# Distances batch by batch into the skewed table, and the first batch placed, normalised and rotated alone

### What does this kernel compute?

```python
D = sqrt(max(aa + bb - 2.0 * (a @ b.T), 0.0))       # a: ctx (120, 256), b: layernorm(x) (256, 256)
R[i, j] = D[i, j] + min(R[i-1, j], R[i, j-1], R[i-1, j-1])
i_idx, j_idx, valid = backtrack(R)                  # from the last corner to (0, 0)
expanded = zeros((256, 256)).at[j_idx].add(a[i_idx] * valid[:, None])
x = x + expanded
n = layernorm(x)
h = n + attention(rms_norm(n, norm1_w), Wq, Wk, Wv, Wo)   # rope on the input, 16 heads, 4 groups
out = n_and_attention + moe(rms_norm(h, norm2_w), ...)    # top 2 of 8 experts
```

### What does the change do?

The distances: the moments of each batch are taken as it lands, ScalarE takes the deviation and the square root batch by batch, and the squared norms of the normalised rows come from the variance (`bb`), by a small matmul with the identity, instead of a squared copy and ones. There is no DRAM tensor between: GpSimd fills `DS` in SBUF with the large number and each chunk of each batch is copied from `dd` into its partition by a DMA of its own, three chunks of a batch issued by SyncE and five by GpSimd, 64 in all. The loads of the weights are issued behind them.

Behind the walk: the batches are placed and normalised in three groups, batch 0 alone, batches 1 to 3, and 4 to 7. The inverse deviations are made on ScalarE by Ln and Exp. The matmuls of batches 6 and 7, their addition and the statistics of the third group stand between the `qkv1` and `qt0` steps of the first batch's preparation. `rope(0)` needs the first group alone, and the first fetches of expert weights stand behind `rope(1)`. The last batch's router matmuls are narrower.

```diff
+        EARLY = 6
+        JOINT = [(0, 1), (1, 4), (4, 8)]
+
+        def joint(b):
+            return [k for k, (lo, hi) in enumerate(JOINT) if lo <= b < hi][0]
...
+            sp.wait_ge(s_cst, 1)
+            sp.dma_start(rcost[:, PADR - 1, 0:CW], bigt[0:B, 0:CW]).then_inc(s_fill, 16)
+            sp.wait_ge(s_ds, 1)
+            for b in range(B):
+                sp.wait_ge(s_dist, b + 1)
+                for c in range(NC - SW, NC):
+                    lane = LANES * b + NC - 1 - c
+                    sp.dma_start(DS[lane:lane + 1, c:c + T1, :], dd[:, b, c * CW:(c + 1) * CW]).then_inc(s_dst, 16)
...
-            for i in range(4):
-                sp.dma_start(dsk.rearrange("t p k -> t (p k)")[:, i * 1024:(i + 1) * 1024], bigt[:, :]).then_inc(s_fill, 16)
-            sp.dma_start(rcost[:, PADR - 1, 0:CW], bigt[0:B, 0:CW]).then_inc(s_fill, 16)
-            sp.wait_ge(s_fill, 80)
-            sp.wait_ge(s_dist, 1)
-            for b in range(B):
-                dst = bass.AP(dsk.tensor, b * LANES * CW + (NC - 1) * CW,
-                              [[P * CW, T1], [(P - 1) * CW, NC], [1, CW]])
-                sp.dma_start(dst, dd[:, b, :].rearrange("i (c k) -> i c k", c=NC)).then_inc(s_dst, 16)
-            sp.wait_ge(s_dst, 128)
-            for i in range(4):
-                n = SLOTS // 4
-                sp.dma_start(DS[:, i * n:(i + 1) * n, :],
-                             dsk[i * n:(i + 1) * n].rearrange("t p k -> p t k")).then_inc(s_dld[i], 16)
...
+            pool.memset(DS[:, :, :], BIG).then_inc(s_ds, 1)
...
+            pool.wait_ge(s_ds, 1)
+            for b in range(B):
+                pool.wait_ge(s_dist, b + 1)
+                for c in range(NC - SW):
+                    lane = LANES * b + NC - 1 - c
+                    pool.dma_start(DS[lane:lane + 1, c:c + T1, :], dd[:, b, c * CW:(c + 1) * CW]).then_inc(s_dsp, 16)
+            pool.memset(KZ[:, :, :, :].bitcast(fp32), 0.0).then_inc(s_kz, 1)
...
+                pool.wait_ge(s_r2, joint(b) + 1)
...
-            pool.wait_ge(s_x1, 2 * B)
-            pool.wait_ge(s_bT, 1)
             pool.wait_ge(s_r2, 1)
-            fetch(0)
-            fetch(1)
+            rope(0)
             pool.memset(V[:, :, :, :], 0.0).then_inc(s_vz, 1)
-            rope(0)
             for b in range(B + 1):
                 if b + 1 < B:
                     rope(b + 1)
                 if b == 0:
+                    pool.wait_ge(s_x1, 2 * B)
+                    pool.wait_ge(s_bT, 1)
+                    fetch(0)
+                    fetch(1)
                     high(0)
                     low(0)
...
-            act.wait_ge(s_var, 1)
-            act.activation(sd[:, :], mv[:, :, 1], ACT.Sqrt, bias=eps5[:, :]).then_inc(s_sd, 1)
+
+            def deviation(b):
+                act.wait_ge(s_var, b + 1)
+                act.activation(sd[:, 2 * b:2 * b + 2], mv[:, 2 * b:2 * b + 2, 1], ACT.Sqrt, bias=eps5[:, :]).then_inc(s_sd, 1)
+
+            def distance(b):
+                act.wait_ge(s_d2, b + 1)
+                act.activation(dd[:, b, :], dd[:, b, :], ACT.Sqrt).then_inc(s_dist, 1)
+
+            deviation(0)
             for b in range(B):
                 q = b % 2
+                if b + 1 < B:
+                    deviation(b + 1)
                 act.wait_ge(s_x[b], 32)
                 if b:
                     act.wait_ge(s_aa, b)
@@ -675,10 +702,11 @@
                 act.wait_ge(s_lnp, b + 1)
                 if b >= 2:
                     act.wait_ge(s_d2p, b - 1)
-                act.activation(lnT[:, q], flat(pT[q]), ACT.Copy)
-                act.activation(sqT[:, q], flat(pT[q]), ACT.Square).then_inc(s_lnT, 1)
-            act.wait_ge(s_d2, B)
-            act.activation(dd[:, :, :], dd[:, :, :], ACT.Sqrt).then_inc(s_dist, 1)
+                act.activation(lnT[:, q], flat(pT[q]), ACT.Copy).then_inc(s_lnT, 1)
+                if b >= 2:
+                    distance(b - 2)
+            distance(B - 2)
+            distance(B - 1)
...
-            act.wait_ge(s_st2, 1)
-            act.activation(sd[:, :], mv[:, :, 1], ACT.Sqrt, bias=eps5[:, :]).then_inc(s_sq2, 1)
+            act.preload_act_table_set("natural_log_exp_and_others")
+
+            def deviations(k):
+                lo, hi = 2 * JOINT[k][0], 2 * JOINT[k][1]
+                act.wait_ge(s_st2, 2 * k + 1)
+                link(act.activation(sd[:, lo:hi], mv[:, lo:hi, 1], ACT.Ln, bias=eps5[:, :]))
+                act.activation(rs[:, lo:hi], sd[:, lo:hi], ACT.Exp, scale=-0.5).then_inc(s_sq2, 1)
+                act.wait_ge(s_st2, 2 * k + 2)
+                link(act.activation(lnm[:, lo:hi], ms[:, lo:hi], ACT.Ln, bias=eps6[:, :]))
+                act.activation(r2[:, lo:hi], lnm[:, lo:hi], ACT.Exp, scale=-0.5).then_inc(s_sq2, 1)
+
             act.wait_ge(s_padrow, 3)
-            act.wait_ge(s_st2, 2)
-            act.activation(sd[:, :], ms[:, :], ACT.Sqrt, bias=eps6[:, :]).then_inc(s_sq2, 1)
-            act.preload_act_table_set("natural_log_exp_and_others")
+            deviations(0)
+            deviations(1)
...
                 prep(name, 0)
+                if name == "qkv1":
+                    deviations(2)
+            act.wait_ge(s_x1, 2 * B)
+            act.dma_start(b3b[:, :, :], A["b3"].partition_broadcast(P)).then_inc(s_b, 16)
...
-                    last = pe.matmul(o, ones[:, 0:T1], sqT[:, q, c * S:(c + 1) * S], start=False, stop=(c == 1))
+                for u in range(2):
+                    last = pe.matmul(o[:, u * P:(u + 1) * P], bb[:, 2 * b + u:2 * b + u + 1].to_broadcast([P, T1]), ident[:, :],
+                                     start=False, stop=(u == 1))
...
-                pe.wait_ge(s_ln, 2 * b + 2)
                 pe.wait_ge(s_x[b], 32)
                 if b >= 2:
                     pe.wait_ge(s_lnT, b - 1)
                     pe.wait_ge(s_cT, b - 1)
                 for c in range(2):
+                    last = pe.transpose(pC[q][:, c, 0:T1], C[:, b, c * P:(c + 1) * P], ident[0:T1, 0:T1])
+                last.then_inc(s_cp, 1)
+                pe.wait_ge(s_ln, 2 * b + 2)
+                for c in range(2):
                     for u in range(2):
-                        pe.transpose(pT[q][:, c, u * P:(u + 1) * P], LN[:, b % 2, u, c * P:(c + 1) * P], ident[:, :])
-                for c in range(2):
-                    last = pe.transpose(pC[q][:, c, 0:T1], C[:, b, c * P:(c + 1) * P], ident[0:T1, 0:T1])
+                        last = pe.transpose(pT[q][:, c, u * P:(u + 1) * P], LN[:, b % 2, u, c * P:(c + 1) * P], ident[:, :])
                 last.then_inc(s_lnp, 1)
...
-            for b in range(B):
+            def placed(b):
                 q = b % 2
                 pe.wait_ge(s_pm, b + 1)
                 if b >= 2:
                     pe.wait_ge(s_x1, 2 * (b - 1))
                 for u in range(2):
-                    last = pe.matmul(pT[q][:, u, :], Pm[:, b, u * P:(u + 1) * P], C[:, b, :], start=True, stop=True)
+                    last = pe.matmul(XP[q][:, u, :], Pm[:, b, u * P:(u + 1) * P], C[:, b, :], start=True, stop=True)
                 last.then_inc(s_xp, 1)

-
+            for b in range(EARLY):
+                placed(b)
...
-                            last = pe.matmul(m[:, 0, u * P:(u + 1) * P], hT[:, c, u * P:(u + 1) * P], wide(wr[:, c, :]),
+                            w, n = (wide(wr[:, c, :]), P) if b < B - 1 else (wr[:, c, :], NE)
+                            last = pe.matmul(m[:, 0, u * P:u * P + n], hT[:, c, u * P:(u + 1) * P], w,
...
-                    copies = P // ((n + 1) * NE)
+                    copies = P // ((n + 1) * NE) if b < B - 1 else 1
...
-            for b in range(B):
+            def moments(b):
                 dve.wait_ge(s_x[b], 32)
                 for u in (2 * b, 2 * b + 1):
                     last = dve.bn_stats(st[:, u, :], X[:, u, :])
-            link(last)
-            for u in range(NT):
-                last = dve.bn_aggr(mv[:, u, :], st[:, u, :])
-            last.then_inc(s_var, 1)
-            dve.wait_ge(s_sd, 1)
-            link(dve.reciprocal(rs[:, :], sd[:, :]))
+                link(last)
+                for u in (2 * b, 2 * b + 1):
+                    last = dve.bn_aggr(mv[:, u, :], st[:, u, :])
+                last.then_inc(s_var, 1)
+
+            def d2(b):
+                q = b % 2
+                dve.wait_ge(s_d2p, b + 1)
+                dve.wait_ge(s_aa, b + 1)
+                dve.tensor_scalar(dd[:, b, :], pD[q][0:T1, 0, :], aa[:, b:b + 1], 0.0, ALU.add, ALU.max).then_inc(s_d2, 1)
+
+            moments(0)
+            for b in range(B):
+                q, two = b % 2, slice(2 * b, 2 * b + 2)
+                if b + 1 < B:
+                    moments(b + 1)
+                dve.wait_ge(s_cp, b + 1)
+                if b >= 2:
+                    dve.wait_ge(s_d2p, b - 1)
+                dve.tensor_scalar(cT2[:, q].rearrange("p (c i) -> p c i", c=2), pC[q][:, :, 0:T1], -2.0, None, ALU.mult).then_inc(s_cT, 1)
```

(153 more changed lines are left out.)

19 lines of the change are left out of this document (4 added, 15 removed).

### What does the profiler show before the change?

The page is one execution under the profiler, slowest core; times in us unless marked ns, Lnnn a source line. Parts: engine busy times, 40 slices in busy tenths (PEclk is TensorE's granted clock), DMA queues, the critical chain, the costliest instruction groups (busy, mean ns, idle before and its releaser), DMA issues. The chain is left out here.

```text
span 947.2 us, 16072 instructions
## 1 busy us (share of the span) xinstructions
PE 642.6 (68%) x5046; PEld 578.1 (61%) x5046; DVE 535.4 (57%) x1767; ACT 341.4 (36%) x1113; POOL 334.5 (35%) x390
## 2 busy tenths in 40 slices
PE   0710000052788888887875299799999799999994
PEld 0510000031576667666764299799999799999994
DVE  4328887983767676767765235445544444444542
ACT  1310000001466776767764133233333233333331
POOL 4000000006823143333032428846747822325431
PEclk9965555575779999989999599899999899999998
DMA  8153110003710010010011366969397951221221
GB/s 230 42 88 63 29 30 15 14 0 133 222 46 13 12 37 22 12 46 12 12 46 46 108 181 188 289 138 283 76 259 211 275 120 22 35 32 30 67 31 17
DMA packets 84235, 83.68 MB, mean 88 GB/s; under 512 B 43368, under 2 KB 72272, under 8 KB 84048
## 3 DMA queue, kind: packets, MB, share of 16 engines
q0 software_dynamic: 26880, 60.11, 22.8%
q1 hardware_dynamic: 52432, 21.26, 9.8%
q10 hardware_dynamic: 4864, 1.60, 0.7%
HBM read 64.51 MB, written 18.38 MB: 88 GB/s over the span
## 5 line engine op out<-in xcount | busy, mean ns | idle before, releaser
L1054 PE MATMUL bank<-KZ,wsplit 128*128 128x256 f32 x1920 | 255.3, 287 | 15.3 <-POOL wsplit L578 13.8
L1054 PEld LDWEIGHTS bank<-KZ,wsplit 128*128 128x128 f32 x1920 | 242.7, 194 | 17.2 <-issue 17.2
L1428 DVE SCALAR_TENSOR_TENSOR bank<-bank,b2T,X 128x256 f32<-128x256 f32 x160 | 78.9, 493 | 190.1 <-ACT X L826 190.1
L826 ACT ACTIVATE X<-bank,b1T 128x256 f32<-128x256 f32 x160 | 75.8, 474 | 254.7 <-PE bank L1054 252.8
L1069 PE MATMUL bank<-wsplit,QT 128*128 128x256 f32 x960 | 140.8, 286 | 8.2 <-DVE QT L1413 6.0
L1069 PEld LDWEIGHTS bank<-wsplit,QT 128*128 128x128 f32 x960 | 123.5, 188 | 16.9 <-DVE QT L1413 10.1
L993 PE MATMUL bank<-ident,attention 128*128 128x128 f32 x384 | 69.7, 293 | 38.2 <-ACT attention L789 19.8
L867 PE MATMUL bank<-CE,rowin 8*120 8x15 f32 x2 | 0.6, 366 | 136.6 <-DVE align L1164 136.6
L558 POOL DMA_DIRECT2D raw<-in_W x24 | 19.7, 820 | 202.6 <-DVE r L1212 196.4
L982 PE MATMUL bank<-KZ,QT 128*128 128x128 f32 (+1 forms) x256 | 82.6, 347 | 4.7 <-ACT KZ L748 4.7
L867 PEld LDWEIGHTS bank<-CE,rowin 8*120 8x120 f32 x2 | 0.5, 293 | 137.0 <-DVE align L1164 137.0
(11 more groups left out here) (228 smaller groups left out, 1162.3 us busy)
## 6 DMA issues: line engine op xcount, KB each, us to landing
raw<-in_W POOLq DMA_DIRECT2D x24, 1024.0 KB, 6.6
wsplit<-in_W POOLq DMA_DIRECT2D x24, 1024.0 KB, 9.3
X<-expert_rows SPq DMA_DIRECT2D x21, 256.0 KB, 2.7
expert_rows<-padrow SPq DMA_DIRECT2D x8, 260.0 KB, 2.5
X<-in_x SPq DMA_DIRECT2D x8, 256.0 KB, 4.9
dist_skewed<-align SPq DMA_DIRECT2D x4, 512.0 KB
align<-dist_skewed SPq DMA_DIRECT2D x4, 512.0 KB, 6.8
out<-X SPq DMA_DIRECT2D x8, 256.0 KB, 2.1
```

Of the source, the lines that this page charges most:

```text
L826: act.activation(silu[:, f % 2, :], HB[f % 3][:, 0, :], ACT.Silu, bias=b1T[:, e, f:f + 1]).then_inc(s_silu, 1)
L1054: last = pe.matmul(HB[f % 3][:, j, :], w[:, c, o], x[:, c, :], start=(c == 0 and k == 0), stop=(c == 1 and k == 2))
L1428: dve.scalar_tensor_tensor(HB[f % 3][:, 0, :], HB[f % 3][:, 1, :], b2T[:, e, f:f + 1], silu[:, f % 2, :], ALU.add, ALU.mult).then_inc(s_hb, 1)
```

### What were the times without the change?

| | before |
|---|---|
| time, median of 3 runs | 947.19 us (943.9 to 947.59) |
| the profiled execution, time / span | 948.97 us / 947.2 us |
| busy: PE, PEld, DVE, ACT, POOL (us) | 642.6, 578.1, 535.4, 341.4, 334.5 |
| granted clock of TensorE, mean | 0.864 |
| first slot of the walk starts on VectorE | 68.30 us |
| GpSimd starts to rotate batch 0 | 223.32 us |
| first scores on TensorE | 245.62 us |

### What was predicted before the run?

Up to the first scores the kernel was taken as one chain with TensorE idle, so the starts of the first slot and first scores count. Savings of 18 + 8, near 26 us, gave 921 us, range 911 to 933.

### What happened to the run time?

Faster: a run takes 3.3% less time than it did.

| | before | after |
|---|---|---|
| time, median | 947.39 us (943.9 to 949.78, 4 runs) | 917.31 us (915.93 to 919.06, 4 runs) |
| span of the profiled execution | 947.2 us | 915.2 us |
| first slot of the walk | 68.30 us | 50.70 us |
| placing of batch 0 starts | 197.90 us | 181.92 us |
| GpSimd starts to rotate batch 0 | 223.32 us | 189.56 us |

The ratio is 0.9667, 95% interval 0.9633 to 0.9702: 30.1 us less by the medians, 32.0 us by the two traces. The traces split it up: 17.6 us at the first slot, of which the walk gives back 1.6; 9.0 between the placing and the first scores; 3.3 in the first attention batch; 3.7 in the experts. Batches 1 to 7 lost 0.3 and the routing gained 0.3, so 17.6 - 1.6 + 9.0 + 3.3 + 3.7 is 32.0.

A forecast was written before the change was run, and what follows sets the result against it.

The forecast's parts named there:

- the two main terms: Up to the first scores: 18 us saved at the first slot and 8 us behind the walk, near 26 us together.
- First slot near 50 us, 18 us saved: Before the walk: distances start as each batch lands, so the first slot moves from 68.30 to near 50 us.
- All of it the store to DRAM and the load back: Before the first slot: the 15 us after the last VectorE work were all put down to the trip through DRAM.
- GpSimd's 40 issues bound the front about equally: Before the walk: 40 copies at 0.82 us take 33 us, from about 12 to 45, binding about equally with the distances.
- The walk itself is as it was: In the walk: no change was expected from the new kernel.
- the front term: Ahead of the walk: the earlier first slot, 18 us saved, with the walk unchanged.
- First scores 8 us earlier behind the walk: Between walk and first scores: rotation starts some 16 us earlier, but VectorE's remaining work leaves about 8 us.
- Behind them the work is the same: Behind the first scores: the same work but for two narrower router steps, worth half a microsecond at most.

### Why was the prediction right, and where it was not?

The time was forecast at 921 us and measured at 917.31, 30.1 us less than before where 26 were expected; the direction and the two main terms hold. By the two traces 32.0 us were saved: 25.0 up to the first scores, where the forecast has its 26, and 7.0 behind them, where it has nothing. The two terms missed by 2 and 1 us in opposite directions.

**The main cause of the outcome** is that the stretch up to the first scores, a chain through VectorE, became 25 us shorter: they start at 220.66 us instead of 245.62, and the rest of the kernel follows. 16.0 us of it are there when the placing starts, 9.0 come between the placing and the first scores. With the distance half alone the placing started at 180.6 us and the time fell by 23.8 us; with the groups alone the 47.7 us from placing to scores became 38.7 and the time fell by 20.1 us. (These two add up to 13.8 us more than the change's 30.1. Both carry the shifted tensors, below, which are worth 4.6 us by themselves; the rest is not accounted for.) TensorE was said to be idle in this stretch. It is busy for 46 of the 245.6 us before, in the distances and the projections; only in the walk and the backtracking, 1.5 us of 129.6, is that so.

**First slot near 50 us, 18 us saved: right, 50.70, with some luck.** The pace was estimated at 3.3 us a batch and was 3.5; the distances were done at 40.7 us, 38 was said. GpSimd's copies were to begin at about 12 us and began at 20.2, which their lower price made good; for the landing some 3 us were put without a measurement, and it took 4.4 behind GpSimd's last issue. The 17.6 us are those of one pair of traces: five kernels with one square root for all batches started the walk at 64.7 to 68.3 us, four with direct copies at 49.3 to 50.7.

**"All of it the store to DRAM and the load back", the 15 us before the first slot: misread as the place of the gain.** The sentence suggests that dropping the trip is what pays. 1.9 us of the 15 were the one square root on ScalarE. Before, VectorE's last distance started at 52.94 us and the first slot at 68.30; after, 39.7 and 50.70. So 13.2 us come from distances that end earlier, and 4.4 from what stands behind them. With the distances made batch by batch and sent through DRAM as before, the first slot came at 47.8 us and the kernel took 918.03 us, a ratio of 0.968 where the changed kernel has 0.9667: the trip through DRAM costs nothing that shows once only one batch's store is left behind the last square root.

**GpSimd's 40 issues bound the front about equally: half right.** One costs 0.53 us, not 0.82. GpSimd waits for the square roots until the last three come 1.3 us apart; only there do the issues count, 5.6 us on GpSimd (40.7 to 46.3) and 5.0 on SyncE. The fetch of 1 MB, at 0.82 us, was a poor model for a small copy, on the safe side.

**"The walk itself is as it was": missed by 1.6 us.** The 128 slots took 80.8 us from first to last start and 79.4 before (the whole walk lost 1.6), and four steps of GpSimd's preparation of the rotation tables, 2.9 us, now fall into them. The scan line of the slots (duration in ns min/median/max), before and after:

```profile
L1131 DVE TENSOR_TENSOR_SCAN align<-mn,align x128: 283/285/288, 68.6 to 148.0; 128x32 f32<-128x32 f32 x128
L1187 DVE TENSOR_TENSOR_SCAN align<-mn,align x128: 283/285/737, 51.0 to 131.9; 128x32 f32<-128x32 f32 x128
```

A scan of 285 ns took up to 737; before, none took over 288. The whole walk took 129.5 to 129.6 us in the five kernels with one square root for all batches and 131.0 to 131.4 in the five with one for each batch. With the first slot at 17.6 us the front term was 16.0, not 18.

**First scores 8 us earlier behind the walk: right, 9.0, by the way that was given.** The rotation starts 17.8 us earlier against the placing (16 was said), VectorE could go on with the projections 15.5 us earlier, and the third group's adding and statistics take 6.5 us of that back (7 was said).

**"Behind them the work is the same", so nothing is saved behind the first scores: the step that failed.** The instructions are the same, the time is not: 694.5 us from the first scores to the end against 701.6, 7 us less where half a microsecond was allowed. 3.7 us are in the experts. The change declares three small tensors, 192 bytes a partition, in the middle of the others, and all that are declared behind them move. With these tensors added to the kernel before, unused, its experts took 399.7 us instead of 404.3 and it became 4.6 us faster, ratio 0.995 (0.9921 to 0.998); with the changed kernel's declared last, its experts took 402.8 us instead of 400.6. That the place of the tensors is the cause is shown. Why it is, and which of the moved tensors matters, is not: TensorE is busy 369 to 370 us of the stretch in one layout and 362 to 363 in the other, at a granted clock of 0.97 in all four.

Another 3.3 us are in the first attention batch, 47.6 us against 50.9. It belongs to the groups: five kernels with them had 45.8 to 47.7 us, five without 49.6 to 51.4. The clock alone does not explain it (0.85 in the changed kernel, 0.87 with the distances alone, which took 49.6), but the length goes with it within each five: the shortest with the groups, 45.8 and 46.4 us, had 0.92 and 0.95, and the longest without, 50.9 and 51.4, had 0.82. In the changed kernel TensorE was busy 0.7 us less than before and idle 2.7 us less; with its distances sent through DRAM it was busy 4.6 us less and idle as long as before. VectorE's steps were held up less by GpSimd's splitting of the first weights: two of them took 4.32 and 2.99 us before, 0.73 and 0.49 after. But moving the first of the two out of the way in the kernel before made the other one 4.37 us long and left the time where it was, ratio 0.9992 (0.9962 to 1.0021). And in the changed kernel with its distances through DRAM the second took 2.77 us in a batch of 46.4. So the cause of these 3.3 us stays open.

That GpSimd holds VectorE up is also what the Trainium skill says, in Trainium Architecture — The Big Picture, What this means for kernel authors: of the engine side of SBUF only the port pair shared by VectorE and GpSimd contends, by "an exclusive lock (not a bandwidth split)". The traces agree, with a cast of 0.29 us that took 4.37 and ended 0.15 us behind the splitting steps beside it.

The Trainium skill, in Perfetto Trace Analysis, What "DMA-bound" means, reads solid issue slices on an engine's queue as the making of descriptors and not the movement of data. The trace agrees for the last copies: GpSimd's slices end at 46.3 us and the table is complete at 50.7.

### What carries over to other kernels?

Where a serial phase waits for a batch of results, first ask when the last result is ready, and only then how it travels: here 13 us were in the one and 4 in the other, and with the first mended the old way of travelling was as good as the new. An early start of the first item is paid for by the work that is put behind it, so charge the move with what now stands in the middle (6.5 of 15.5 us here). And when the time changes in a stage that no line of the diff touches, look at what moved in memory: 192 unused bytes a partition ahead of the operands made this kernel half a per cent faster.

### What did the runs show of the hardware?

- Moving the tensors in SBUF by 192 bytes a partition changed the mean of a 128x256 float32 matmul of the experts between 286 or 287 and 283 ns (medians 281 and 279) with the same instructions, in both directions. The experts' stretch took 402.8 us and more in the four traces without the shift, 400.6 and less in the six with it.
- A VectorE cast from SBUF to SBUF beside two 128x1024 steps of GpSimd, 4.7 us together, wasn't slowed in proportion but held until both were done: the same cast of 0.29 us took 0.49 to 4.37 us, and in all ten traces it ended 0.14 to 0.17 us behind them, also where it had begun in the first of the two. VectorE's steps that read PSUM kept their time in the same stretch: a reduction over 128x256 took 0.41 us and the 128x512 `QS` step 0.68, as away from GpSimd's steps.
- A direct copy of 120 pieces of 128 bytes into one partition costs GpSimd 0.53 us to issue and SyncE 0.81, where a fetch of 1 MB costs GpSimd 0.82.
